# One gathered tile in eleven chunks is fetched row by row from the SyncE and ScalarE queues

**Trace summary.** One profiled execution on the slowest core, in us unless ns is written; L12 is line 12 of the kernel. 1 busy time (PEld: TensorE's weight loads), 2 busy tenths in 40 slices (PEclk: granted clock), 3 DMA queues, 4 the chain that ended last, 5 costly groups with the idle time before them and its releaser, 6 DMA issues.

```text
span 3692.7 us, 67371 instructions
## 1 busy us (share of the span) xinstructions
PE 3178.3 (86%) x17646; PEld 1709.7 (46%) x18002; DVE 1785.9 (48%) x3851; ACT 503.0 (14%) x1294; POOL 2738.5 (74%) x2895
## 2 busy tenths in 40 slices
PE   2556788989998989898999999999999998989896
PEld 2444444444444444444444444444444444445445
DVE  5533344444544445454545454544444545445445
ACT  3321111111111111111111111111111111111112
POOL 7777777777777777777777777777777777777771
PEclk8555699999999999999999999999999999999995
DMA  7222311111111111111111111111111111111112
GB/s 213 70 64 55 72 42 37 41 38 41 38 40 39 40 38 41 38 38 41 38 41 38 41 38 41 38 41 38 41 38 41 39 40 39 41 38 41 38 36 45
DMA packets 177938, 171.56 MB, mean 46 GB/s; under 512 B 60287, under 2 KB 116943, under 8 KB 177286
## 3 DMA queue, kind: packets, MB, share of 16 engines
q0 software_dynamic: 92560, 97.43, 14.2%
q1 hardware_dynamic: 85107, 71.80, 7.0%
HBM read 152.78 MB, written 16.21 MB: 46 GB/s over the span
## 4 chain that ended last, share of the span: by engine, by line
POOL 68%; issue 25%; DMA 2%; PE 2%; DVE 1%; POOLq 1%; ACT 0%; DVEq 0%; ACTq 0%
POOL rows L508 67%; DMA rows<-table,idx 2%; POOL raw L497 1%; PE psum L854 1%; DMA raw<-in_x,side_all 0%; POOLq L505 0%; POOLq L513 0%; PE psum L793 0%; DVE rows L984 0%; ACT msg L594 0%; POOLq L506 0%; ACT idx L597 0%; PE psum L774 0%; DVE raw_total L944 0%; DVE dst_all L963 0%
## 5 line engine op out<-in xcount | busy, mean ns | idle before, releaser
L508 POOL DMA_INDIRECT rows<-table,idx x2820 | 2677.3, 949 | 859.6 <-issue 849.6
L793 PE MATMUL psum<-region 128*128 128x512 bf16 x9590 | 2211.7, 385 | 29.1 <-issue 19.6
L793 PEld LDWEIGHTS psum<-region 128*128 128x128 bf16 x9945 | 967.9, 99 | 1264.3 <-issue 201.2
L774 PE MATMUL psum<-hot,msg 128*65 128x64 f32 x6250 | 518.8, 234 | 323.0 <-DVE hot L991 315.4
L774 PEld LDWEIGHTS psum<-hot,msg 128*65 128x65 f32 x6250 | 474.7, 147 | 532.1 <-DVE hot L991 467.3
L991 DVE TENSOR_TENSOR hot<-dst_all,psum 128x320 f32<-128x320 f32 x625 | 304.6, 487 | 742.1 <-issue 742.1
L984 DVE TENSOR_TENSOR rows<-rows,psum 128x320 f32<-128x320 f32 x564 | 274.0, 486 | 785.5 <-DMA rows<-table,idx 767.6
L594 ACT ACTIVATE msg<-rows 128x320 f32<-128x320 f32 x564 | 265.4, 471 | 2832.0 <-DVE rows L984 2828.4
L1062 DVE TENSOR_TENSOR region<-region,psum 128x896 bf16<-128x896 int32 x510 | 517.4, 1014 | 6.5
L734 PE MATMUL psum<-w_edge,edge 81*128 81x320 f32 x1128 | 465.9, 497 | 50.9 <-issue 50.7
L734 PEld LDWEIGHTS psum<-w_edge,edge 81*128 81x128 f32 x1128 | 184.2, 205 | 60.2 <-issue 60.0
(11 more groups left out here) (135 smaller groups left out, 516.1 us busy)
## 6 DMA issues: line engine op xcount, KB each, us to landing
rows<-table,idx POOLq DMA_INDIRECT x2820
edge<-in_edge_t SPq DMA_DIRECT2D x564, 40.0 KB
region<-in_side_row SPq DMA_DIRECT2D x51, 256.0 KB
region<-in_side_row SPq DMA_DIRECT2D x51, 64.0 KB, 2.9
hT_dram<-hT SPq DMA_DIRECT2D x10, 312.5 KB, 3.1
hT<-hT_dram SPq DMA_DIRECT2D x10, 312.5 KB
region<-table SPq DMA_DIRECT2D x6, 512.0 KB, 3.7
region<-in_x SPq DMA_DIRECT2D x5, 600.0 KB
```

Source lines behind the costliest of these rows:

```text
L508: nc.gpsimd.indirect_dma_start(out=rows[:, k, t * H:(t + 1) * H], out_offset=None, in_=table[0:N, :], in_offset=bass.IndirectOffsetOnAxis( ...
L774: last = nc.tensor.matmul(ps_seg[0:H + 1, 0:W], msg[:, at, t, :], hot[:, t, :], start=(t == 0), stop=(t == T - 1))
L793: last = nc.tensor.matmul(ps_dense[t][:, 0:G * H], lane_hot[half][:, a - lo, :], lanes[:, a, piece, :], start=(a == 0 and piece == 0), sto ...
```

**Starting point.**

| what | value |
|---|---|
| time, median of 3 (range) | 3694.84 us (3694.57 to 3695.82) |
| profiled execution, its own time | 3694.53 us |
| its span | 3692.7 us |
| GpSimd busy | 2738.5 us, 74%, 2895 instructions |
| TensorE matmul busy | 3178.3 us, 86% |
| VectorE busy | 1785.9 us, 48% |
| ScalarE busy | 503.0 us, 14% |
| DMA, mean over the span | 46 GB/s |

**Reference program.**

```python
h = jnp.maximum(_layernorm(x, axis=-1), 0.0)          # 12500 x 64
# _L0_gnn_ref(h, edge_attr_16, edge_index, ...):
src_feat = node_features[src]                          # 400000 x 64
msg = jnp.concatenate([src_feat, edge_features], axis=-1)   # 400000 x 80
msg = jax.nn.gelu(msg @ W1 + b1)
msg = msg @ W2 + b2
agg = jax.ops.segment_sum(msg, dst, num_segments=node_features.shape[0])
upd = jnp.concatenate([node_features, agg], axis=-1)
h = upd @ W3 + b3
# layernorm of h, scale, bias, gelu, + node_features
return x + _L0_gnn_ref(...)
```

**Patch.** In each super round one tile of rows (the fifth) of one main chunk, the second of the round (`SPARE`), and the fifth tile of the dense chunk exchange their ways. The dense selection now picks the fifth tile of the main chunk into its slot of `rows`, and GpSimd gathers only four tiles for it. The 128 rows of the dense chunk's fifth tile are brought by 128 transfers of one row (256 bytes) each. SyncE begins 80 of them and ScalarE 48, in eight batches of 10 and 6 that follow the work of the last eight chunks of the round before; each batch first loads its row numbers from a list in SBUF into registers, and a row number gives the address in `table`. The first list, and each later one, comes by a small transfer. The dense chunks' argument waits for the single rows as well. The last dense chunk keeps its five selected tiles. The gather loop of GpSimd is now written by super rounds.

```diff
+        FAR = bass.ds((T - 1) * H, H)
+        def row_values(engine, rows_list, i, n):
+            _, found = nc.values_load_multi_w_load_instructions(
+                rows_list[0:1, i * n:(i + 1) * n], engines=bass.OrderedEngineSet([engine]), min_val=0, max_val=N - 1,
+                skip_runtime_bounds_check_because="src names a node")
+            return found
...
+            def load_list(b):
+                sp.dma_start(sp_list[:], far_row[bass.ds(b, 1), 0:SP_ROWS]).then_inc(sp_list_landed, 16)
+            def fetch_rows(b, i, first=False):
+                n = SP_ROWS // BATCHES
+                if i == 0:
+                    sp.wait_ge(sp_list_landed, 16 * b + 16)
+                    if not first:
+                        sp.wait_ge(msg_ready, super_chunk(b - 1, TURN) + 1)
+                    sp.nop(nofuse=True)
+                for j, row in enumerate(row_values(mybir.EngineType.SP, sp_list, i, n)):
+                    e = i * n + j
+                    sp.dma_start(rows[e:e + 1, SLOTS, FAR], table[bass.ds(row, 1), :]).then_inc(
+                        sp_far_landed[i * SP_PARTS // BATCHES], 16)
+                if i == BATCHES - 1:
+                    load_list(b + 1)
...
             def super_round(s, last=False):      # SyncE
...
                         next_key(s + 1, d)
+                    if not last and p > TURN:
+                        fetch_rows(s + 1, p - TURN - 1)
...
+            def gather(n, k, tiles, landed):
                 pool.wait_ge(idx_ready, n + 1)
                 pool.nop(nofuse=True)
-                for t in range(T):
+                for t in range(tiles):
...
+            with pool.Fori(0, S) as i:
+                for d in range(STEPS):
+                    k = ring(MAIN0 + d)
+                    if d == SPARE:
+                        gather(super_main(i, d), k, T - 1, part_landed)
+                    else:
+                        gather(super_main(i, d), k, T, rows_landed[k])
...
             def super_round(s, last=False):      # ScalarE, fetch_rows as above with 48 rows, 6 a batch
                 for p in range(SUPER):
                     d = step_at(p)
                     if d is None:
                         dense_message(s, super_place(p))
                     else:
                         message(super_main(s, d), ring(MAIN0 + d), super_chunk(s, p), super_place(p))
+                    if not last and p > TURN:
+                        fetch_rows(s + 1, p - TURN - 1)
...
             def super_argument(s, d, c, at):     # VectorE, for d == SPARE
+                dve.wait_ge(part_landed, 16 * (T - 1) * s + 16 * (T - 1))
+                dve.wait_ge(dense_ready, s * T + T)
...
-            def dense_argument(b, c, at):
+            def dense_argument(b, c, at, far=True):
                 dve.wait_ge(dense_ready, b * T + T)
+                if far:
+                    for landed in sp_far_landed:
+                        dve.wait_ge(landed, b * (16 * SP_ROWS // SP_PARTS) + 16 * SP_ROWS // SP_PARTS)
+                    for landed in act_far_landed:
+                        dve.wait_ge(landed, b * (16 * ACT_ROWS // ACT_PARTS) + 16 * ACT_ROWS // ACT_PARTS)
```

More of the change, by code:

```diff
@@ L48, with gnn_layer @@
 TURN = 2
+SPARE = 1
+BATCHES = 8
+SP_ROWS = 80
+ACT_ROWS = P - SP_ROWS
+SP_PARTS, ACT_PARTS = 4, 2
 LN1_EPS = 1e-5
 LN2_EPS = 1e-6
-def gnn_layer(nc, x, src_t, side_t, side_row, dst_t, edge_t, side_edge_t, w1, b1, w2_t, b2, w3, b3, ln_scale, ln_bias, out):
+def gnn_layer(nc, x, src_t, side_t, side_row, far_row, dst_t, edge_t, side_edge_t, w1, b1, w2_t, b2, w3, b3, ln_scale, ln_bias, out):
     N, H = x.shape
@@ L177, in gnn_layer @@
         mask = sb("mask", [P, T, G])
+        sp_list = sb("sp_list", [1, SP_ROWS], I32)
+        act_list = sb("act_list", [1, ACT_ROWS], I32)
         lane_key = sb("lane_key", [P, A1])
@@ L226, in gnn_layer @@
         rows_landed = [sem(f"rows_landed{s}") for s in range(SLOTS)]
+        sp_list_landed, act_list_landed, part_landed = sem("sp_list_landed"), sem("act_list_landed"), sem("part_landed")
+        sp_far_landed = [sem(f"sp_far_landed{i}") for i in range(SP_PARTS)]
+        act_far_landed = [sem(f"act_far_landed{i}") for i in range(ACT_PARTS)]
         ranges_landed, out_stored = sem("ranges_landed"), sem("out_stored")
@@ L351, in _ @@
             load_side_edges(0)
+            sp.dma_start(sp_list[:], far_row[0:1, 0:SP_ROWS]).then_inc(sp_list_landed, 16)
             with sp.Fori(0, NB // 2) as i:
@@ L447, in _ @@
                     load_q(j // 2, q_back)
+                if 2 <= j < 2 + BATCHES:
+                    fetch_rows(0, j - 2, first=True)
             def super_round(s, last=False):
@@ L462, in _ @@
             super_round(S - 1, last=True)
+            sp.wait_ge(sp_list_landed, 16 * S + 16)
             sp.wait_ge(burst_done, STEPS * DENSE)
@@ L503, in _ @@
             pool.wait_ge(table_stored, 16 * 2 * NB)
-            def gather(n, k):
+            def gather(n, k, tiles, landed):
                 pool.wait_ge(idx_ready, n + 1)
                 pool.nop(nofuse=True)
-                for t in range(T):
+                for t in range(tiles):
                     nc.gpsimd.indirect_dma_start(
@@ L510, in gather @@
                         in_offset=bass.IndirectOffsetOnAxis(ap=idx[:, k, t:t + 1], axis=0),
-                    ).then_inc(rows_landed[k], 16)
-            with pool.Fori(0, MAINS // SLOTS) as i:
+                    ).then_inc(landed, 16)
+            with pool.Fori(0, RAW) as i:
                 for k in range(SLOTS):
-                    gather(i * SLOTS + k, k)
-            for k in range(MAINS % SLOTS):
-                gather(MAINS - MAINS % SLOTS + k, k)
+                    gather(i * SLOTS + k, k, T, rows_landed[k])
+            for n in range(RAW * SLOTS, MAIN0):
+                gather(n, ring(n), T, rows_landed[ring(n)])
+            with pool.Fori(0, S) as i:
[5 more added lines that the diff above has]
+                        gather(super_main(i, d), k, T, rows_landed[k])
             pool.wait_ge(r_stored, 32)
@@ L561, in _, with load_list, fetch_rows @@
             node_copies(NB // 2 - 1, False, True)
+            def load_list(b):
+                nc.scalar.dma_start(act_list[:], far_row[bass.ds(b, 1), SP_ROWS:P]).then_inc(act_list_landed, 16)
+            def fetch_rows(b, i, first=False):
+                n = ACT_ROWS // BATCHES
+                if i == 0:
+                    act.wait_ge(act_list_landed, 16 * b + 16)
+                    if not first:
+                        act.wait_ge(msg_ready, super_chunk(b - 1, TURN) + 1)
+                    act.nop(nofuse=True)
+                for j, row in enumerate(row_values(mybir.EngineType.Activation, act_list, i, n)):
+                    e = SP_ROWS + i * n + j
+                    nc.scalar.dma_start(rows[e:e + 1, SLOTS, FAR], table[bass.ds(row, 1), :]).then_inc(
+                        act_far_landed[i * ACT_PARTS // BATCHES], 16)
+                if i == BATCHES - 1:
+                    load_list(b + 1)
+            nc.scalar.dma_start(act_list[:], far_row[0:1, SP_ROWS:P]).then_inc(act_list_landed, 16)
             act.wait_ge(src_landed, 32)
@@ L644, in _, with super_round @@
                 message(n, ring(n), PRE0 + j, j % 2)
-            def super_round(s):
+                if 2 <= j < 2 + BATCHES:
+                    fetch_rows(0, j - 2, first=True)
+            def super_round(s, last=False):
                 for p in range(SUPER):
@@ L652, in super_round @@
                         message(super_main(s, d), ring(MAIN0 + d), super_chunk(s, p), super_place(p))
-            with act.Fori(0, S) as s:
+                    if not last and p > TURN:
+                        fetch_rows(s + 1, p - TURN - 1)
+            with act.Fori(0, S - 1) as s:
                 super_round(s)
+            super_round(S - 1, last=True)
+            act.wait_ge(act_list_landed, 16 * S + 16)
             dense_message(S, 0)
@@ L987, in super_argument @@
             def super_argument(s, d, c, at):
-                argument(2 * s + (MAIN0 + d) // SLOTS, ring(MAIN0 + d), c, at)
+                k, r = ring(MAIN0 + d), 2 * s + (MAIN0 + d) // SLOTS
+                if d != SPARE:
+                    argument(s + (MAIN0 + d) // SLOTS - 1 if k == ring(MAIN0 + SPARE) else r, k, c, at)
+                    return
+                dve.wait_ge(part_landed, 16 * (T - 1) * s + 16 * (T - 1))
+                dve.wait_ge(dense_ready, s * T + T)
+                dve.wait_ge(u_ready, c + 1)
+                nc.vector.tensor_tensor(rows[:, k, :], rows[:, k, :], ps_edge[at][:, 0:T * H],
+                                        ALU.add).then_inc(z_ready, 1)
             def one_hot(rel_c):
@@ L1075, in make_mask, with pick @@
                     ALU.is_equal).then_inc(mask_ready, 1)
-            def pick(b, t):
+            def pick(b, t, k=SLOTS):
                 dve.wait_ge(burst_done, b * STEPS + 2 * t + 2)
@@ L1086, in pick @@
```

(18 more changed lines are left out.)

**Predicted.** GpSimd's stream of gathers was taken to bound the kernel: 3694.8 - 62.4 = 3632.4 us, plus about 2 us for longer waits before the dense chunk, gave 3634 us, range 3624 to 3735.

**After the run.** Run time went down by 1.5%.

The changed kernel took 3640.22 us (median of 4, 3637.35 to 3640.58) beside 3694.7 us of the kernel before: ratio 0.985, 95% interval 0.9833 to 0.9867, faster by 54.5 us. The profiled execution took 3640.0 us, its span is 3638.2 us.

A forecast was written before the change was run, and what follows sets the result against it.

The forecast's parts named there:

- The main cause: GpSimd's stream of gathers in the super rounds: one gather fewer in each of 50 rounds, 50 x 1.248 = 62.4 us off.
- room for its waits: TensorE in a super round: busy 57.1 us of a new round of 61.15 us, some 4 us left for its waits.
- what the change gives back: Ahead of the dense chunk: longer waits, about 2 us added to the sum.
- The price of a row: Single-row transfers on SyncE: 0.4 to 0.6 us each, register and address work included, 32 to 48 us for 80.
- the room for it: SyncE's queue in a round: 80 single-row transfers and edge loads of about 5 us fit into 61 us.
- The strongest way to the slower side: SyncE: 0.75 us a row, 65 us a round, dense chunk waits, about 3825 us; slower at all had chance 0.27.
- ScalarE hides its share: ScalarE's 48 transfers a round: 19 to 29 us added, in pieces of about 3 us, hidden by TensorE's selection.

**Why the prediction was right, and where it was off.**

**The main cause: GpSimd never waits, and one gather in 50 was taken off it.** It was forecast that the stream of gathers bounds the kernel at 1.248 us each and that 50 fewer save 62.4 us. Measured were 54.5 us (3694.7 to 3640.22), and the stream alone became 54.8 us shorter (3536.9 to 3482.1 us). With the transfers kept and 51 gathers added again, into a tile that nobody reads, the kernel took 3706.53 us beside 3696.86 us of the kernel before, 64.2 us above the changed kernel (each taken against the kernel before of its own series) for 63.6 us of gathers. So nothing else in the change saved more than a few microseconds.

**TensorE does not bound the new round.** Forecast: 57 us of work in a round of 61, room for its waits. It was busy 737 of 800 us, and with GpSimd still without a real wait the round was 61.21 us. That the chain of waits gives 6% to TensorE is a coincidence of an index copy with the usual 0.3 us between two gathers; the gathers started at least 15.6 us behind the copies that they need.

**The step that was mis-sized: what the change gives back.** The prediction gave back about 2 us, for longer waits before the dense chunk. That wait is 0.6 us in the whole run. What came back is 7.6 us, within the gathers, which the sum had at their old spacing of 1.248 us: of the 2592 gathers after 310 us, 36 took 1.05 to 1.20 us and not 0.94, 6.5 us more than the 4 such gathers before had cost. All 36 overlap one operation, VectorE's shift of 512 integer keys (0.42 us), which starts just ahead of them. With this shift cut to 8 columns and all transfers kept, none of the 36 was left and the kernel took 3635.07 us beside 3696.86.

The collision is one of phase. Before, the shift mostly fell 0.5 to 0.94 us behind the start of a gather; then it was the shift that took up to 0.64 us, and the gather took 0.94. With the single-row transfers the 512-key shift starts within 0.2 us ahead of a gather, 41 times of 51. The shorter round is not what moved it: with the gather put back, and so at 62.57 us a round, it was 46 of 51, and without the transfers, at 61.11 us a round, 2 of 51 (with 88 rows on SyncE, where SyncE sets the pace, 13). What moves with the transfers is the landing of the gathers, on which VectorE's addition waits; the shift starts 2.4 us behind the addition in both kernels. The profile tells landings for a part of the gathers of two runs, here without the transfers, then with them (us, least, median, most):

```profile
DMA to landing us min/median/max: 2.3/2.4/5.3
```

```profile
DMA to landing us min/median/max: 2.3/2.8/3.5
```

The 0.4 us more is about the step of the shift, from some 0.7 to some 1.15 us behind the start of a gather. That this later landing is the cause of the phase is a reading of these rows; no run changed it alone.

The Trainium skill, page "SBUF — State Buffer", section "Who interferes with whom", says that VectorE's `tensor_scalar` in a two-port mode and GpSimd's writing of descriptors want the same port pair, and that whoever starts first holds it for its whole instruction while the other blocks. No row names the shift's mode. The traces agree as to who is stretched in both orders, but the gather lost 0.22 us, less than the 0.35 us of the shift that was left when it started.

**The price of a row was right, the room for it was not.** Forecast were 0.4 to 0.6 us a row on SyncE with its register load, 32 to 48 us for 80 of them, 5 us for the edges. A row took 0.40 us to begin, and the load of ten row numbers 1.1 or 2.3 us, 0.11 to 0.23 us a row; with its load and the small gaps a row took 0.59 us on average, 47.5 us a round. That is at the upper end, and the rest of SyncE's round, with a pause of 4.9 us that no row had shown, is 13 us and not 5. From the waits that are left, 7.2 of 800 us in rounds of 61.21 us, SyncE needs 60.7 us a round; in the run with the gather put back, 24.4 of 800 us in rounds of 62.57 us, it needs 60.7 us again. It fits by half a microsecond. The strongest way to the slower side, a SyncE that can't keep up, was thus the right one to name, and it was nearer than the sum made it look: not because a row cost 0.75 us, but because the rest of the round cost 8 us more than the term for it. (The 3825 us that were named for it lay outside the range, which ended at 3735.) With 88 of the 128 rows on SyncE and nothing else changed, the kernel took 3731.03 us, slower than the kernel before, the chain of waits lay on SyncE for 61% and the dense chunk waited 104.9 us for its rows.

**ScalarE hides its share.** Six rows took it 2.3 us and their register load 0.9 or 1.5 us, with the gaps 3.4 or 4.0 us in a piece instead of the 3 us forecast. With all transfers gone from both queues the kernel took 3634.0 us, against 3635.07 us with the transfers and the short shift. The two intervals overlap, so at most a few microseconds are left for any effect of ScalarE or of the small transfers other than the collision.

**What to carry to other kernels.**

Where one queue never waits, the gain of taking an item off it is its spacing times its count; look for the work's new home by the waits of that queue, and count the register loads, everything else of its round and its pauses, since it is full long before its busy row says anything. A split between two queues has an edge: eight rows more of 128 turned a gain of 54.5 us into a loss of 34. When transfers are added beside a stream of gathers, look once at what VectorE operation now starts just ahead of a descriptor write.

**What the runs showed that was not expected.**

- A register load of a list on SyncE took either 1.12 or 2.25 us for 10 numbers (median with 11: 2.46 us, least 1.32), so 0.20 to 0.21 us for each more number. The kind goes by the place in the round: with 10 numbers every second of the eight loads is short, with 11 only the first and the fifth. ScalarE's six took 0.91 or 1.50 us. The reason for the two levels is open.
- The pause of SyncE at the jump back, 4.6 to 5.4 us in every round with 80 rows, with the gather put back or not, was 0.63 us with 88 rows. In the first case three or four packets of the instruction queue lie in it (two in one round with the gather put back), in the second none, so loading instructions is the likely cause. No run tested it, and why the longer loop of the 88 rows does without is open.
- The 36 long gathers explain 6.5 of the 7.6 us. After 310 us the stream was 9.2 us above 1.248 us a gather in the changed kernel and 1.6 us in the kernel before, 4.2 us with the transfers and the short shift, and 1.3 us without the transfers. The 4.2 us sit in many gathers of 0.95 to 0.97 us (818 against 311 without transfers). The transfers alone don't make them: the changed kernel, with all of them, had 364, and the kernel before 304. What does is open.
